# Local attention layers: another order of the norm pieces, and attention units issued in steps of two

**Profiler page.** One profiled execution on the slowest core, in us unless ns is written; L12 is line 12 of the kernel. 1 busy time (PEld: TensorE's weight loads), 2 busy tenths in 40 slices (PEclk: granted clock), 3 DMA queues, 4 the chain that ended last, 5 costly groups with the idle time before them and its releaser, 6 DMA issues. The chain is left out here.

```text
span 3041.0 us, 46901 instructions; the slowest of 8 cores (2988.3 to 3041.0 us)
## 1 busy us (share of the span) xinstructions
PE 2638.7 (87%) x14658; PEld 1192.2 (39%) x14658; DVE 1306.0 (43%) x2333; ACT 1586.5 (52%) x2206; POOL 285.9 (9%) x446
## 2 busy tenths in 40 slices
PE   5989999989999999935577777999998777799996
PEld 2433333333333333311333344555554334455552
DVE  1223332323223222117656656544435665565436
ACT  0167668877789989906255557211111455621124
POOL 2000100010010000013100021001100000200200
PEclk9999999999999999965888888999999988799997
DMA  7143524144143132057300014222221000433402
GB/s 115 23 75 56 106 40 100 32 72 94 26 72 64 20 69 53 9 103 231 76 6 6 8 15 70 32 32 42 35 42 21 12 9 3 84 88 60 77 1 84
DMA packets 119702, 164.57 MB, mean 54 GB/s; under 512 B 11374, under 2 KB 85168, under 8 KB 119332
## 3 DMA queue, kind: packets, MB, share of 16 engines
q0 software_dynamic: 67904, 93.11, 20.5%
q1 hardware_dynamic: 51556, 68.36, 7.5%
HBM read 229.02 MB, written 28.24 MB: 85 GB/s over the span
## 5 line engine op out<-in xcount | busy, mean ns | idle before, releaser
L812 ACT ACTIVATE LA_ex<-psAll 128x768 bf16<-128x768 f32 (+3 forms) x1128 | 932.6, 855 | 205.7 <-PE psAll L728 128.9
L1779 ACT ACTIVATE LF_gl<-psAll,pvc 128x412 bf16<-128x412 f32 (+2 forms) x198 | 118.0, 596 | 597.2 <-PE psAll L1696 597.0
L728 PE MATMUL psAll<-LA_Q,LA_K 64*128 64x384 bf16 (+3 forms) x2256 | 393.7, 345 | 17.6 <-ACT LA_ex L812 9.9
L747 PE MATMUL psAll<-LA_ex,LA_V 128*65 128x384 bf16 (+3 forms) x1128 | 388.3, 344 | 0.1
L751 PE MATMUL psAll<-LA_ex,LA_V 128*128 128x384 bf16 (+3 forms) x1128 | 381.9, 339 | 0.3 <-DVE LA_nb L831 0.2
L1914 DVE SCALAR_TENSOR_TENSOR LF_h<-psAll,pvc,LF_gl 128x412 bf16<-128x412 f32 (+2 forms) x198 | 126.0, 636 | 433.0 <-ACT LF_gl L1779 422.1
L728 PEld LDWEIGHTS psAll<-LA_Q,LA_K 64*128 64x128 bf16 x2256 | 110.3, 93 | 402.2 <-issue 398.3
L1382 ACT ACTIVATE LL_ex<-psAll,bias_l 128x768 bf16<-128x768 f32 (+8 forms) x220 | 171.1, 801 | 121.4 <-PE psAll L1320 116.6
L842 DVE RECIPROCAL LA_rd<-LA_rd 128x384 f32<-128x384 f32 (+2 forms) x48 | 136.1, 2834 | 203.6 <-DMA LA_rd<-denspill 203.5
L1284 PE MATMUL psAll<-LXB,LWA 128*128 128x384 bf16 (+3 forms) x832 | 148.5, 343 | 57.7 <-PEq L921 25.4
L1886 DVE TENSOR_TENSOR LX<-LX,psAll 128x412 f32<-128x412 f32 (+2 forms) x360 | 187.2, 564 | 7.2 <-PE psAll L1675 7.1
(11 more groups left out here) (176 smaller groups left out, 3222.5 us busy)
## 6 DMA issues: line engine op xcount, KB each, us to landing
LWA<-w POOLq DMA_DIRECT2D x54, 256.0 KB, 8.5
LA_W<-wqc POOLq DMA_DIRECT2D x48, 256.0 KB, 4.0
LA_W<-woc POOLq DMA_DIRECT2D x48, 256.0 KB, 4.5
LA_W<-wkc POOLq DMA_DIRECT2D x40, 256.0 KB, 4.4
LF_WB<-w POOLq DMA_DIRECT2D x36, 256.0 KB, 15.3
LL_r<-rspill SPq DMA_DIRECT2D x16, 412.0 KB, 5.2
x0spill<-LX SPq DMA_DIRECT2D x4, 1648.0 KB, 9.3
LF_x_sq<-x0spill SPq DMA_DIRECT2D x32, 193.5 KB, 3.4
```

What stands on the lines that cost most here:

```text
L728: mm = pe.matmul(B.bank(2 * (n % 2) + side)[:, lo:w], K[64 * side:64 * side + 64, hp, kb * 128:(kb + 1) * 128], Q[64 * side:64 * side + 64 ...
L747: pe.matmul(AV[0][0:65, lo:w], V4[:, kb, hp, 0:65], ex[n % NEX][:, 0, lo:w], start=(kb == 0), stop=last)
L812: a.activation(out=ex[n % NEX][:, :, lo:w], in_=B.ps[:, 2 * (n % 2):2 * (n % 2) + 2, lo:w], func=AF.Exp, scale=0.125).then_inc(exp_d, 1)
```

**Starting point.**

- median of 3 runs: 3035.21 us (3032.09 to 3279.03)
- the profiled execution: 3042.61 us; span of its slowest core (3) 3041.0 us
- spans, cores 0, 2, 4, 6 (role E): 2988.8, 2993.6, 2988.8, 2988.3 us
- spans, cores 1, 3, 5, 7 (role L): 3029.4, 3041.0, 3035.5, 3034.5 us
- busy on core 3: TensorE 87%, ScalarE 52%, VectorE 43%, GpSimd 9%

**Reference program.**

```python
x = layernorm(x + causal_attention(x))            # 16 heads of 64, 4096 tokens
y = x
for l in range(2):                                # two local layers
    q, k, v = split(shift_token(y) @ wqkv[l])     # 8 heads of 64
    q, k = l2norm(q) * q_scale[l], l2norm(k) * k_scale[l]
    q, k = rotary_xpos(q, k)
    y = y + local_attention(q * 8, k, v) @ wo[l]  # the 512 keys before, and the own one
    y = y + geglu_ffn(layernorm(shift_token(y)))
out = layernorm(x + y)
```

**Patch.** In `local_events` the events ahead of the first unit (`lead`, which replaces `first`) run through all tiles in one list, with the value projections put behind the third key pair instead of in every tile; `beside` puts the events of the next tile in another order. The units are issued in steps of two: both S, then the mask of the unit before, both A, then the rest, and last the mask of the step's first unit. In the lead ScalarE, no longer VectorE, copies the projection out of PSUM. The squares of keys (and of the first tile's queries) are written to where the result will stand, in place of one shared buffer `sqb`, which only the other queries still use. The scaling of the rotation tables moves from a tile's first R to its first T.

```diff
@@ -1054,30 +1054,32 @@
         blocks = list(range(b0, b0 + nb))
         return [("V", p, tuple(blocks[i:i + 2])) for i in range(0, nb, 2)]
 
-    def first(p):
-
-        un = [(kq, j) for kq in (("k",) if p < 0 else ("k", "q")) for j in range(2)]
-        vb = values(p)
-        out = [("R", p) + un[0]]
-        for i in range(len(un)):
-            out.append(("R", p) + un[i + 1] if i + 1 < len(un) else vb.pop(0))
-            out.append(("N", p) + un[i])
-            if len(vb) > 1 and i == len(un) - 2:
+    def lead():
+
+        ps = list(range(-nh, 1))
+        un = [(p, kq, j) for p in ps for kq in (("k",) if p < 0 else ("k", "q")) for j in range(2)]
+        vb = [v for p in ps for v in values(p)]
+        out = [("R",) + un[0]]
+        for i, u in enumerate(un):
+            if i + 1 < len(un):
+                out.append(("R",) + un[i + 1])
+            else:
                 out.append(vb.pop(0))
-            out.append(("T", p) + un[i])
-        return out
+            out.append(("N",) + u)
+            if i >= len(un) - len(vb) - 1 and vb[1:]:
+                out.append(vb.pop(0))
+            out.append(("T",) + u)
+        return out + vb
 
     def beside(p):
 
         k0, k1, q0, q1 = ("k", 0), ("k", 1), ("q", 0), ("q", 1)
         v0, v1 = (values(p) + [None])[:2]
-        return [("R", p) + k0, ("N", p) + k0, ("R", p) + k1, ("T", p) + k0, ("N", p) + k1,
-                ("R", p) + q0, ("T", p) + k1, ("N", p) + q0, ("R", p) + q1, ("T", p) + q0,
-                v0, ("N", p) + q1, v1, ("T", p) + q1]
-
-    ev = []
-    for p in range(-nh, 1):
-        ev += first(p)
+        return [("R", p) + k0, ("R", p) + k1, ("N", p) + k0, ("T", p) + k0, ("R", p) + q0,
+                ("N", p) + k1, ("T", p) + k1, v0, ("N", p) + q0, ("R", p) + q1, ("T", p) + q0,
+                v1, ("N", p) + q1, ("T", p) + q1]
+
+    ev = lead()
     groups = [tile_groups(R, l, t) for t in range(NLQ)]
     units = [(t, hp, g) for t in range(NLQ) for hp in range(4) for g in groups[t]]
     begin = [units.index((t, 0, groups[t][0])) for t in range(NLQ)] + [len(units)]
@@ -1100,9 +1102,12 @@
                 if e is None:
                     continue
                 at_aux.setdefault(begin[t] + 1 + m * (begin[t + 1] - begin[t]) // 13, []).append(e)
-    for i in range(len(units) + LLAG + 8):
-        for part in (at_k, at_a, at_s, at_o, at_aux, at_m):
-            ev += part.get(i, [])
+    for i in range(0, len(units) + LLAG + 8, 2):
+        for part in (at_s, at_a, at_o, at_aux, at_m):
+            ev += part.get(i, []) + part.get(i + 1, [])
+            if part is at_s:
+                ev += at_k.get(i, [])
+        ev += at_k.get(i + 1, [])
     return ev
 
 
@@ -1148,6 +1153,7 @@
     NKR = 13 if -(-R.T[l] // 128) == 13 else 12
     u_done = B.sem(f"lo{l}_unit")
     rawd = B.sem(f"lo{l}_raw")
+    rawl = B.sem(f"lo{l}_raw_lead")
     sqd = B.sem(f"lo{l}_sq")
     lnn = B.sem(f"lo{l}_norm_ln")
     rsd = B.sem(f"lo{l}_norm_rs")
@@ -1180,7 +1186,12 @@
             PLACE[ev] = len(BYPLACE)
             BYPLACE.append(ev)
 
-    NEV = [ev for ev in EV if ev[0] == "N"]
+    def in_place(p, kq):
+
+        return kq == "k" or p <= 0
+
+    NSQB = [ev for ev in EV if ev[0] == "N" and not in_place(ev[1], ev[2])]
+    NLEAD = sum(1 for ev in EV if ev[0] == "R" and ev[1] <= 0)
 
     def blocks(p):
         return HALO_BLOCKS[p] if p < 0 else LB[p][:2]
@@ -1219,6 +1230,22 @@
             s = PLACE[ev] % 3
             return B.ps[:, 2 * s:2 * s + 2, 0:w]
 
+        def result(p, kq, j, w):
+            if kq == "q":
+                return Qr[:, 2 * j:2 * j + 2, 0:w]
+            m0 = blocks(p)[0] % NKR
+            return Kr[:, 2 * j:2 * j + 2, m0 * 128:m0 * 128 + w]
+
+        def squares(p, kq, j, w):
+            return result(p, kq, j, w) if in_place(p, kq) else sqb[:, :, 0:w]
+
+        def wait_raw(eng, k):
+
+            if k < NLEAD:
+                eng.wait_ge(rawl, k + 1)
+            else:
+                eng.wait_ge(rawd, k + 1 - NLEAD)
+
         def release(eng, ev):
 
             i = PLACE[ev]
@@ -1227,7 +1254,7 @@
             old = BYPLACE[i - 3]
             k = NUM[old] + 1
             if old[0] == "R":
-                eng.wait_ge(rawd, k)
+                wait_raw(eng, k - 1)
             elif old[0] == "N":
                 eng.wait_ge(lnn, k)
             elif old[0] == "T":
@@ -1290,14 +1317,14 @@
                         r0, w = tile(p)
                         pe.wait_ge(sqd, k + 1)
                         for i in range(2):
-                            mm = pe.matmul(B.bank(s2 + i)[:, 0:w], B.hs2, sqb[:, i, 0:w],
+                            mm = pe.matmul(B.bank(s2 + i)[:, 0:w], B.hs2, squares(p, kq, j, w)[:, i, :],
                                            start=True, stop=True)
                         mm.then_inc(u_done, 1)
                     elif ev[0] == "T":
                         p, kq, j = ev[1:]
                         r0, w = tile(p)
                         o = l * 256 + (0 if kq == "k" else 128)
-                        pe.wait_ge(rawd, k + 1)
+                        wait_raw(pe, k)
                         for i in range(2):
                             mm = pe.matmul(B.bank(s2 + i)[:, 0:w], B.P2s[:, o:o + 128],
                                            raw[k % 2][:, i, 0:w], start=True, stop=True)
@@ -1362,7 +1389,13 @@
             def _(a):
                 for ev in EV:
                     k = NUM[ev]
-                    if ev[0] == "N":
+                    if ev[0] == "R" and k < NLEAD:
+                        r0, w = tile(ev[1])
+                        a.wait_ge(u_done, PLACE[ev] + 1)
+                        if k >= 2:
+                            a.wait_ge(outd, k - 1)
+                        a.copy(out=raw[k % 2][:, :, 0:w], in_=pset(ev, w)).then_inc(rawl, 1)
+                    elif ev[0] == "N":
                         p, kq, j = ev[1:]
                         r0, w = tile(p)
                         a.wait_ge(u_done, PLACE[ev] + 1)
@@ -1397,40 +1430,34 @@
 
             @block.vector
             def _(v):
-                seen = -NH - 1
                 v.memset(Vr[:, :, :, 64:128], 1.0).then_inc(one_d, 1)
                 for ev in EV:
                     k = NUM[ev]
                     if ev[0] == "R":
                         p, kq, j = ev[1:]
                         r0, w = tile(p)
-                        if p != seen:
-                            seen = p
+                        if k >= NLEAD:
+                            v.wait_ge(u_done, PLACE[ev] + 1)
+                            v.wait_ge(outd, k - 1)
+                            v.tensor_copy(out=raw[k % 2][:, :, 0:w], in_=pset(ev, w)).then_inc(rawd, 1)
+                        wait_raw(v, k)
+                        if ("N", p, kq, j) in NSQB[1:]:
+                            v.wait_ge(u_done, PLACE[NSQB[NSQB.index(("N", p, kq, j)) - 1]] + 1)
+                        v.tensor_mul(out=squares(p, kq, j, w), in0=raw[k % 2][:, :, 0:w],
+                                     in1=raw[k % 2][:, :, 0:w]).then_inc(sqd, 1)
+                    elif ev[0] == "T":
+                        p, kq, j = ev[1:]
+                        r0, w = tile(p)
+                        ct = tab[:, 0:1, 0:w] if kq == "k" else tab[:, 2:3, 0:w]
+                        st = tab[:, 1:2, 0:w] if kq == "k" else tab[:, 3:4, 0:w]
+                        dst = result(p, kq, j, w)
+                        if (kq, j) == ("k", 0):
                             wt = tile(p)[1]
                             v.wait_ge(tab_ld, 16 * (p + NH + 1))
                             v.tensor_scalar_mul(out=tab[:, 0, 0:wt], in0=tab[:, 0, 0:wt],
                                                 scalar1=B.pcol(l, PV_KS)).then_inc(tab_q, 1)
                             v.tensor_scalar_mul(out=tab[:, 2, 0:wt], in0=tab[:, 2, 0:wt],
                                                 scalar1=B.pcol(l, PV_QS)).then_inc(tab_q, 1)
-                        v.wait_ge(u_done, PLACE[ev] + 1)
-                        if k >= 2:
-                            v.wait_ge(outd, k - 1)
-                        v.tensor_copy(out=raw[k % 2][:, :, 0:w], in_=pset(ev, w)).then_inc(rawd, 1)
-                        v.wait_ge(rawd, k + 1)
-                        if k > 0:
-                            v.wait_ge(u_done, PLACE[NEV[k - 1]] + 1)
-                        v.tensor_mul(out=sqb[:, :, 0:w], in0=raw[k % 2][:, :, 0:w],
-                                     in1=raw[k % 2][:, :, 0:w]).then_inc(sqd, 1)
-                    elif ev[0] == "T":
-                        p, kq, j = ev[1:]
-                        r0, w = tile(p)
-                        ct = tab[:, 0:1, 0:w] if kq == "k" else tab[:, 2:3, 0:w]
-                        st = tab[:, 1:2, 0:w] if kq == "k" else tab[:, 3:4, 0:w]
-                        if kq == "k":
-                            m0 = blocks(p)[0] % NKR
-                            dst = Kr[:, 2 * j:2 * j + 2, m0 * 128:m0 * 128 + w]
```

(3 more changed lines are left out.)

**Effect.** Faster: a run takes 1.3% less time than it did.

The changed kernel took 2998.41 us (median of 4 runs, 2995.38 to 2998.56) against 3038.7 us for the kernel before beside it: a ratio of 0.9872, 95% interval 0.985 to 0.9894, so 1.3% faster. Some executions of most kernels here were disturbed on one die and took longer; the ratios and the times of the experiments leave them out (without its one the kernel before took 3035.21 us).

The account below looks back on a forecast made before the run. It took TensorE's waits in list order, with no engine saturated, to set the local layers' time. Saving 7 us in the lead and 8 beside the units, 15 a layer, 30 in both, took 3035 to 3005 us (range 2972 to 3032).

Parts of the forecast that it names:

- The steps of two at nothing, they move no work: Local layers' units: issuing in twos counted as 0 us, only changing which of TensorE, ScalarE and VectorE waits.
- counter-case: Local layers' units: paired scores wait for exponentials, late masks hold up products; 0.2 us a unit, 44 us lost, 3049 us.
- the gain to set against it, 30 us: Both local layers: 15 us saved in each, 7 in the lead and 8 beside the units.
- Half of the wait for the squares, 8 us a layer: Beside the units: of 16.3 us that sums of squares wait for squares, half goes, 8 us a layer.
- The 10.6 us that projections waited for the logarithm: Projections' waits for the logarithm of the norm, which the prediction put at 9.7 us and left unchanged.
- 7 us a layer in the lead: Ahead of the units: of TensorE's 10.85 us idle a layer, 7 us saved, its work staying at 38 us.
- The table scaling no longer holds up the copies: In the lead: scaling rotation tables no longer delays copies out of PSUM; counted within the 7 us a layer.

**Why the prediction was right in time and wrong in its parts.**

The forecast was 3005 us (2972 to 3032), the result 2998.41 us. Its range held, but by luck in part: the new order and the later table scaling gave far more than it counted, the units in steps of two took 48 us back, and 12 us came from a place that it did not look at.

**The main cause.** The odd cores (role L) end last. The kernel became 1.3% faster because a new order of events on fixed lists removed waits for VectorE, and gave half of that back by one misplaced event. By runs of parts of the change: the rewritten lead (the pieces ahead of the first attention unit), with the later scaling of the rotation tables, brought the kernel from about 3040 to 3002.2 us; the new order of norm pieces on top brought it to 2950.7 us; the units in steps of two brought it back up to 2998.4 us.

**"The steps of two at nothing, they move no work": this step failed.** They cost 48 us with the new order and 72 us with the old one (3002.2 against 3074.0 us). The argument that no work moves was true, and beside the point. In a step, the first unit's mask came last in VectorE's list, behind the copy and squares of the next projection, behind a rotation or behind a division; TensorE's product then waited for the mask, 32.1 us in one layer on core 3 against 6.9 us with single steps. With that mask moved directly behind the two scores, and nothing else changed, the kernel took 2951.7 us. The prediction's own counter-case had this mechanism ("a mask at the end of a step behind a rotation") at 44 us; that half of it was right in mechanism and near in size, and the longest wait for a mask, 2.7 us, was indeed behind a rotation. Its other half, waits for exponentials with two scores back to back, stayed small (some 4.5 us in that layer on core 3). What it had wrong was the gain to set against it, 30 us, where the rest of the change brought 89 us.

**"Half of the wait for the squares, 8 us a layer": right in mechanism, the size missed.** The wait of the sum of squares beside the units of one layer, core 3, was 20.2 us in the kernel before, 10.3 us with the rewritten lead and its later table scaling, and 4.3 us with the new order on top, now behind the copy of the values. The 10.6 us that projections waited for the logarithm, which the prediction left standing, went too; rotations wait 1.5 us for it. With single steps, the new order took 29.0 and 23.6 us from the units of the odd cores' two layers. Part of that is TensorE's clock: on the mean of the odd cores the idle time in the first layer's units fell by 15.6 us, twice the 8 us, and the busy time for the same matmuls by 13.4 us more, as the granted clock rose from 0.88 to 0.94. The prediction counted waits at their own length, and close to half of what the order gave was in the matmuls. In the change as a whole the idle time beside these units did not fall at all (71.4 us before, 73.8 us after, mean of the odd cores): the gain there was the matmuls' 14.7 us, at a granted clock of 0.91 in place of 0.87.

**"7 us a layer in the lead": too high.** It measured 4.2 and 5.3 us. In the first layer on core 3 TensorE now waits 5.3 us for ScalarE's copy and 2.0 us for VectorE, where it had waited 10.6 us for VectorE.

**"The table scaling no longer holds up the copies": seen, and booked in the wrong place.** The prediction named it for the lead alone. It acts on every tile beside the units too: VectorE waited 9.2 us for the tables' transfers in one layer on core 3, with the copy and the squares queued behind. With just this put back for those tiles, the kernel with the new lead went from a ratio of 0.9879 to 0.9964, so by the ratios it is 26 us of the 37 that the rewritten lead brought. Writing the squares in place, the other suspect, made no difference that could be told (0.9873 without against 0.9879 with it).

**Not forecast: 12 us ahead of the changed code.** The odd cores started their first local layer at 1453.5 us in place of 1465.3. With only the even cores changed they started at 1453.9 us. The even cores had finished their first local layer 28 us earlier, their load of feed-forward weights was over when the odd cores read residual rows at the end of attention (on core 2 at most 6 GB/s from 1310 to 1340 us, where it had been 133 to 207), and TensorE waited 15.3 us for these rows in place of 23.2 us on core 3. That the even cores' change moved the start is shown; that it did so through those loads is argued from their times, and a gain in the kernel's time by it alone is not shown. The prediction dealt with core 3 as if it ran alone.

Open: why the clock follows the waits as it does. The longest wait beside the first layer's units on core 3 fell from 6.4 to 2.7 us with the change, but that does not settle it: with the rewritten lead alone it was 2.8 us, with less idle time (64.4 us, mean of the odd cores), and yet the granted clock was 0.88 and not 0.91. Open too are whether the reads of the odd cores were held up in the memory or elsewhere, what the copy on ScalarE is worth alone, and what the new order or the steps would do without the rewritten lead.

**What to carry to other kernels.**

Where every engine walks one list, regrouping events is no neutral act: for each engine, look at what stands between an event that another engine waits for and the head of its queue, and put short work that is ready (here a mask) ahead of an operation that must still wait for its input (here a copy, or the scaling of a table that is still in flight) or of a long chain (here a rotation). Take a bundled change apart before keeping it: this one measured 1.3% faster, and one of its three parts was costing 1.7%. On several cores, a stage that ends earlier moves its loads too, and another core's time may move with it, here by 12 us.

**What the runs showed of the hardware.**

- The time of matmuls is not a constant to which waits are added. The same 1,360 matmuls of the first layer's units, mean of the four odd cores in one execution of each kernel:

| kernel | busy, us | granted clock | idle, us |
|---|---|---|---|
| before | 222.8 | 0.87 | 71.4 |
| rewritten lead | 218.3 | 0.88 | 64.4 |
| the change (lead, order, steps of two) | 208.1 | 0.91 | 73.8 |
| rewritten lead and new order | 204.9 | 0.94 | 48.8 |
| the change with the masks moved | 200.9 | 0.94 | 51.6 |
| rewritten lead and steps of two, old order | 220.2 | 0.855 | 103.2 |

  The amount of idle time alone does not set the clock: 73.8 us went with 0.91, 64.4 us with 0.88, and 103.2 us with 0.855. In the kernel before the four cores had 0.85 to 0.89 at the same idle time within 1.4 us.
- A neighbour's load of 133 to 207 GB/s (core 2, 1310 to 1340 us) went with a wait of 23.2 us for reads on core 3, and one of at most 6 GB/s with a wait of 15.3 us, though core 3 itself moved only 99 GB/s from 1300 to 1350 us in the first case, and 130 GB/s in the second.
